# Summing weighted tiles from PSUM, rounding in PSUM, and an absolute value on ScalarE, in a four-stage convolution kernel

### What does this kernel compute?

```python
x = x + _L0_conv_ref(_gn(x), ...)   # Winograd convolution
x = x + _L1_conv_ref(_gn(x), ...)   # deformable convolution: offsets, bilinear samples, grouped 3x3
x = x + _L2_conv_ref(_gn(x), ...)   # four binary convolutions with batch norm, rounded activations
x = x + _L3_conv_ref(_gn(x), ...)   # convolution + edge term, channel attention
```

```python
def qhtanh(x):
    return jnp.clip(ste_round(jnp.clip(x, -10.0, 10.0) / HT_SCALE), -127.0, 127.0) * HT_SCALE
...
x_b1l0 = qhtanh(out01) + qhtanh(op1)
...
diff_v = xp[:, :, :-2, :] - xp[:, :, 2:, :]
edge_out = jnp.einsum('oc,bchw->bohw', W_edge, jnp.abs(diff_v))
```

### Which lines change?

In the slots of `SUMMED` the weighted tiles 2 and 3 are written back to PSUM, and the running sum in SBUF is added from there; the PSUM buffer is released by the addition instead of the multiplication. The affine output of binary convolutions 1 to 3 stays in PSUM, and the rounding reads it there in two halves; convolution 0 stays as it was. The absolute value of the edge term is taken by ScalarE. The waits follow.

```diff
             def affine(n, name, i):
...
-                    nc.scalar.activation(t_c[:, h * HALF:(h + 1) * HALF] if i < 4 else t_d[:, h * HALF:(h + 1) * HALF],
+                    half = slice(h * HALF, (h + 1) * HALF)
+                    nc.scalar.activation({0: t_c[:, half], 4: t_d[:, half]}.get(i, ps_c[:, h]),
                                          ps_c[:, h], ACT.Identity, bias=bn_bias[:, i:i + 1],
...
             def c_late(n, s):
+                if s == 21:
+                    act.wait_ge(c_dve.sem, c_dve.at(n, "edges"))
+                    nc.scalar.activation(t_d, t_d, ACT.Abs).then_inc(c_act.sem, 1)
...
-                hat_t = col_hat[s % 3][:, t]
-                v.tensor_tensor(hat_t, ps_r[:, (s + t) % 2], hat_t, ALU.mult).then_inc(tile_weighed, 1)
-
-            def sum_tiles(n, s, t):
-
-                hats = col_hat[s % 3]
-                dve.wait_ge(tile_weighed, (n * SLOTS + s) * WT + t + 1)
-                if t == 1:
-                    tiles_added[0] = chain.add(v.tensor_tensor(hats[:, 0], hats[:, 0], hats[:, 1], ALU.add))
+                hat_t, rows_t = col_hat[s % 3][:, t], ps_r[:, (s + t) % 2]
+                if t > 0 and s in SUMMED:
+                    chain.step(v.tensor_tensor(rows_t, rows_t, hat_t, ALU.mult))
+                    total = col_hat[s % 3][:, 0]
+                    dve.wait_ge(tile_weighed, tile)
+                    ins = v.tensor_tensor(total, total, rows_t, ALU.add)
                 else:
-                    chain.upto(tiles_added[0])
-                    v.tensor_tensor(hats[:, 0], hats[:, 0], hats[:, 2], ALU.add).then_inc(tiles_summed, 1)
-
-            tiles_added = [0]
+                    ins = v.tensor_tensor(hat_t, rows_t, hat_t, ALU.mult)
+                ins.then_inc(tile_weighed, 1)
...
+            def rounded_plus_psum(dst, rest):
+
+                for h in range(2):
+                    chain.add(v.tensor_scalar(ps_c[:, h], ps_c[:, h], M, M + 127.0, ALU.add, ALU.min))
+                chain.join()
+                for h in range(2):
+                    half = slice(h * HALF, (h + 1) * HALF)
+                    ins = stt(dst[:, half], ps_c[:, h], M - 127.0, rest[:, half], ALU.max, ALU.subtract)
+                    if h == 0:
+                        chain.add(ins)
+                return ins
...
-                    rounded_plus(tc_, tc_, dn)
+                    rounded_plus_psum(tc_, dn).then_inc(c_dve.sem, 1)
...
-                if at == (21, 2):
-                    chain.join()
-                    stt(td_, td_, -1.0, td_, ALU.mult, ALU.max).then_inc(c_dve.sem, 1)
...
-                for t in range(1 if s in SUMMED else WT):
-                    if s in SUMMED:
-                        pe.wait_ge(tiles_summed, n * len(SUMMED) + SUMMED.index(s) + 1)
-                    else:
-                        pe.wait_ge(tile_weighed, (n * SLOTS + s) * WT + t + 1)
+                    pe.wait_ge(tile_weighed, (n * SLOTS + s) * WT + (WT if s in SUMMED else t + 1))
...
+                            if q == 0 and s in LAST_ROUNDED and live(n - 1):
+                                pe.wait_ge(c_dve.sem, c_dve.at(n - 1, LAST_ROUNDED[s]))
```

More of the change, by code:

```diff
@@ L84 @@
          + [f"patch{j}" for j in range(NPATCH)] + ["coords", "hats"])
-C_DVE = ["moments2", "spread2", "norm2", "relu0", "down", "relu1", "relu2", "x3", "moments3", "spread3", "norm3", "edges",
+C_DVE = ["moments2", "spread2", "norm2", "relu0", "down", "read1", "relu1", "read2", "relu2", "read3", "x3", "moments3", "spread3", "norm3", "edges",
          "out"]
@@ L88 @@
         "conv3b", "mean3", "var3", "edgea", "edgeb", "squeeze", "excite"]
-LAST_READ = {8: "downb", 11: "conv1b", 14: "conv2b", 17: "conv3b", 23: "excite"}
+LAST_READ = {8: "downb", 23: "excite"}
+LAST_ROUNDED = {11: "read1", 14: "read2", 17: "read3"}
 C_ACT = ["std2", "conv0a", "conv0b", "downa", "downb", "conv1a", "conv1b", "conv2a", "conv2b", "conv3a", "conv3b",
-         "std3", "edgea", "edgeb", "squeeze", "excite"]
+         "std3", "edges", "edgea", "edgeb", "squeeze", "excite"]
 V_BIAS0, V_BIASD, V_GAMMA, V_BETA, V_MEAN, V_VAR, V_BIAS3, V_ATT2 = 0, 1, 2, 7, 12, 17, 22, 23
@@ L306, in build @@
         tile_weighed = sem("tile_weighed")
-        tiles_summed = sem("tiles_summed")
         dense_folded = sem("dense_folded")
@@ L1323, in c @@
                     chain.join()
-                    rounded_plus(tc_, tc_, dn)
+                    rounded_plus_psum(tc_, dn).then_inc(c_dve.sem, 1)
                 if at == (9, 2):
                     chain.join()
+                    dve.wait_ge(c_dve.sem, c_dve.at(n, "read1"))
                     chain.step(v.tensor_scalar(dn, tc_, 0.0, 127.0, ALU.max, ALU.min))
@@ L1334, in c @@
                     chain.join()
-                    rounded_plus(tc_, tc_, td_)
+                    rounded_plus_psum(tc_, td_).then_inc(c_dve.sem, 1)
                 if at == (12, 2):
                     chain.join()
+                    dve.wait_ge(c_dve.sem, c_dve.at(n, "read2"))
                     chain.step(v.tensor_scalar(st, tc_, 0.0, 127.0, ALU.max, ALU.min))
@@ L1345, in c @@
                     chain.join()
-                    rounded_plus(tc_, tc_, td_)
+                    rounded_plus_psum(tc_, td_).then_inc(c_dve.sem, 1)
                 if at == (15, 1):
                     chain.join()
+                    dve.wait_ge(c_dve.sem, c_dve.at(n, "read3"))
                     chain.step(v.tensor_scalar(tc_, tc_, 0.0, 127.0, ALU.max, ALU.min))
@@ L1366, in c @@
                     dve.wait_ge(c_dve.sem, c_dve.at(n, "norm3"))
-                    chain.add(v.tensor_tensor(rows(td_), rows_c[:, 0:RS, 0:W], rows_c[:, 2:RS + 2, 0:W],
-                                              ALU.subtract))
-                if at == (21, 2):
-                    chain.join()
-                    stt(td_, td_, -1.0, td_, ALU.mult, ALU.max).then_inc(c_dve.sem, 1)
+                    v.tensor_tensor(rows(td_), rows_c[:, 0:RS, 0:W], rows_c[:, 2:RS + 2, 0:W],
+                                    ALU.subtract).then_inc(c_dve.sem, 1)
                 if at == (23, 1):
@@ L1381, in slot @@
                         weigh_tile(n, s, q)
-                    if q > 0 and s in SUMMED and live(n):
-                        sum_tiles(n, s, q)
                     gathered_block(n, s, q)
@@ L1587, in c @@
                         conv_half(ps_c, h, w_edge_conv, 0, taps_c_rows, last=False)
-                    pe.wait_ge(c_dve.sem, c_dve.at(n, "edges"))
+                    pe.wait_ge(c_act.sem, c_act.at(n, "edges"))
                     for h in range(2):
```

### Where does the old version spend its time?

The page is one execution under the profiler, slowest core; times in us unless marked ns, Lnnn a source line. Parts: engine busy times, 40 slices in busy tenths (PEclk is TensorE's granted clock), DMA queues, the critical chain, the costliest instruction groups (busy, mean ns, idle before and its releaser), DMA issues.

```text
span 4328.9 us, 61705 instructions
## 1 busy us (share of the span) xinstructions
PE 4115.4 (95%) x21925; PEld 1924.0 (44%) x21925; DVE 3191.3 (74%) x6460; ACT 1827.2 (42%) x2008; POOL 3159.8 (73%) x3094
## 2 busy tenths in 40 slices
PE   2899999999999999999999999999999999999993
PEld 2444444444444444444444444444444444444441
DVE  4757787777877777787777877877787777877663
ACT  1344444444444434444444444444444444444431
POOL 1777777777777777777777777777777777777750
PEclk8899999999999999999999999999999999999996
DMA  4677787878878788887877878787887878878762
GB/s 111 216 234 245 238 263 220 265 227 248 256 235 263 227 250 258 245 256 229 261 233 246 270 233 261 223 251 249 245 258 232 258 234 253 260 237 258 240 194 64
DMA packets 480231, 1022.57 MB, mean 236 GB/s; under 512 B 262164, under 2 KB 298356, under 8 KB 475636
## 3 DMA queue, kind: packets, MB, share of 16 engines
q1 hardware_dynamic: 283252, 460.40, 34.7%
q10 hardware_dynamic: 98400, 356.97, 25.4%
q0 software_dynamic: 98304, 201.52, 16.5%
HBM read 862.19 MB, written 73.20 MB: 216 GB/s over the span
## 4 chain that ended last, share of the span: by engine, by line
PE 72%; DVE 13%; POOL 5%; issue 4%; DMA 3%; SPq 1%; ACTq 1%; ACT 1%; POOLq 0%; DVEq 0%
PE ps_r L1506 52%; PE ps_c L1492 5%; POOL ring L599 5%; PE ps_y L1521 4%; PE ps_a L1445 3%; DVE col_hat L1198 2%; PE ps_c L1535 2%; PE ps_a L1492 2%; DMA taps_c<-plane_act 1%; PE ps_y L1542 1%; DVE ps_w L1219 1%; DVE ring L1225 1%; PE ps_a L1483 1%; DVE ring L1221 1%; ACTq L793 1%
## 5 line engine op out<-in xcount | busy, mean ns | idle before, releaser
L599 POOL DMA_INDIRECT ring<-patch_table,idx_part x3072 | 3151.6, 1026 | 1031.6 <-issue 1019.6
L1506 PE MATMUL ps_r<-select,image 128*128 128x512 f32 x6912 | 3160.9, 602 | 21.1 <-DVE col_hat L1198 15.3
L1506 PEld LDWEIGHTS ps_r<-select,image 128*128 128x128 f32 x6912 | 1253.6, 190 | 1424.3 <-issue 1368.9
L1198 DVE TENSOR_TENSOR col_hat<-ps_r,col_hat 128x512 f32<-128x512 f32 x1152 | 790.6, 686 | 919.1 <-PE ps_r L1506 917.8
L649 ACT ACTIVATE select<-row_in,minus_row 128x1536 f32<-128x1536 f32 x384 | 604.8, 1575 | 1042.7 <-PE ps_r L1506 556.9
L651 ACT ACTIVATE select<-select,one_col 128x1536 f32<-128x1536 f32 x384 | 605.3, 1576 | 12.5
L668 ACT COPY samples<-ps_c 128x512 f32<-128x512 f32 x256 | 148.9, 582 | 655.8 <-PE ps_c L1535 655.8
L1219 DVE TENSOR_TENSOR ps_w<-ring,ps_w 128x384 f32<-128x384 f32 x512 | 284.8, 556 | 19.8 <-DMA ring<-patch_table,idx_part 15.2
L1225 DVE TENSOR_TENSOR ring<-ring,ps_w 128x384 f32<-128x384 f32 x512 | 280.3, 547 | 4.4
L1221 DVE TENSOR_TENSOR ring<-ring,ps_w 128x384 f32<-128x384 f32 x512 | 280.2, 547 | 0.0
L1521 PEld LDWEIGHTS ps_y<-col_hat,w_dense 128*32 128x32 f32 x6144 | 143.5, 109 | 297.5 <-issue 245.9
(11 more groups left out here) (233 smaller groups left out, 2588.9 us busy)
## 6 DMA issues: line engine op xcount, KB each, us to landing
col_hat<-coord_table SPq DMA_DIRECT2D x384, 768.0 KB
row_in<-coord_table ACTq DMA_DIRECT2D x384, 768.0 KB
ring<-patch_table,idx_part POOLq DMA_INDIRECT x3072
taps_c<-plane_act SPq DMA_DIRECT2D x135, 268.1 KB
coord_table<-wino ACTq DMA_DIRECT2D x64, 216.0 KB
taps_c<-xn_c ACTq DMA_DIRECT2D x96, 130.0 KB
taps_c<-xn_c SPq DMA_DIRECT2D x96, 130.0 KB
plane_act<-act_c SPq DMA_DIRECT2D x180, 65.0 KB
```

Of the source, the lines that this page charges most:

```text
L599: nc.gpsimd.indirect_dma_start(out=ring[j][:, h % 2, k, :], out_offset=None, in_=table, in_offset=bass.IndirectOffsetOnAxis(ap=idx_part[:, ...
L1198: v.tensor_tensor(hat_t, ps_r[:, (s + t) % 2], hat_t, ALU.mult).then_inc(tile_weighed, 1)
L1506: ins = mm(ps_r[:, (s + t) % 2], image[:, m, t], select[s % 2][:, m], start=(m == 0), stop=(m == PAIRS - 1))
```

### How long did it take before?

| | |
|---|---|
| median of 3 runs | 4324.02 us (4323.59 to 4336.19) |
| profiled execution, span | 4328.9 us |
| TensorE busy | 4115.4 us, 95% |
| VectorE busy | 3191.3 us, 74% |
| ScalarE busy | 1827.2 us, 42% |
| GpSimd busy | 3159.8 us, 73% |
| 3072 gathers on GpSimd | 3151.6 us busy, 1026 ns each, 1031.6 us idle ahead of them |
| chain that ended last | PE 72%, DVE 13%, POOL 5%, issue 4%, DMA 3% |

### Did it help?

The kernel now needs 0.56% more time.

The changed kernel took 4354.81 us (median of 4 runs, 4345.72 to 4356.15) against 4328.15 us before (4 runs beside it); the medians lie 27 us apart, and the ratio is 1.0056 with a 95% interval of 1.004 to 1.0072. The forecast of 4,304 us had the wrong direction, and the time lies outside its range.

A forecast was written before the change was run, and what follows sets the result against it. The prediction took TensorE (991.29 us busy of 1,000) and GpSimd as nearly full, VectorE as having slack. Of at most 114 us saved on gathers it took 20 us off, giving 4,304 us, range 4,268 to 4,336.

The forecast's parts named there:

- TensorE is the bottleneck and gains at most the little it waits: TensorE in steady stretches: idle 0.9%, about 35 us over 4,000 us; only the part from late gathers or sums goes.
- 20 us that VectorE is relieved of: Edge operations on VectorE: 16 of 1.23 us go away, 20 us set against 40 us more for the roundings.
- mostly inside its waits: VectorE's 48 roundings: 2.76 us instead of 1.92 us each, 40 us more, less 20 us for edges, mostly during VectorE's waits.
- gathers are held up by VectorE's additions of two SBUF tiles: GpSimd's gathers: 0.94 us undisturbed, 1.38 us when started inside such an addition, seemingly waiting until VectorE is done.
- the prediction's bound: GpSimd's gathers: at most 384 x 0.18 + 48 x 0.75 + 16 x 0.57 = 114 us saved by removing VectorE's operations.
- The sum: GpSimd's gathers: average delay by random start in a 1.33 us period, 0.18 us per 0.69 us operation, 114 us at most.
- 20 us of the gathers' saving would reach the end: Whole kernel: of at most 114 us saved on GpSimd little reaches the end; 20 us taken off the time.
- The prediction's strongest way to a loss: PSUM buffer of tiles 2 and 3 free 0.7 us later, a tenth of 384 tiles delayed, roundings 20 us: 4,350 us; slower 0.21.

### Why was the prediction wrong?

The main cause of the loss is the place of the edge's absolute value in ScalarE's order. Moved alone to ScalarE, behind the hat functions of the next slot, it made the kernel 0.60% slower (medians of 4356.16 us and 4332.88 us; the whole change made it 0.56% slower). With the whole change, but the same instruction placed ahead of those hat functions, the loss was 0.12% (4338.54 us and 4333.29 us). A second, smaller cause is the longer rounding of binary convolution 1: alone, it made the kernel 0.22% slower (4345.02 us and 4332.88 us).

- **That TensorE is the bottleneck and gains at most the little it waits** was right. It was busy for 991 us of 1,000 before. But a bound on the gain is no bound on the loss: here TensorE hardly rests, and each new wait became time.
- **The edge was counted as 20 us that VectorE is relieved of, and ScalarE's side was left out.** This is the main step that failed: ScalarE's side was put at nothing, without a reason. The absolute value got shorter (1.05 us on ScalarE, 1.23 us on VectorE), and ScalarE is busy for only 42%. But the kernel fixes ScalarE's order, and ahead of the absolute value stand stores to issue (one stood for 4.0 us) and then 3.2 us of hat functions. In one image of the changed kernel the differences lay ready for 4.7 us, and TensorE waited 1.30 us for what VectorE used to deliver in time; over the profile these waits are 12.3 us, and were 0.0 before. With only the edge moved, single waits went up to 3.8 us and came to 18.6 us in all, and behind the longest of them the granted clock was 0.51 for 3.4 us.
- **The longer roundings were to lie "mostly inside its waits"**, that is, to cost VectorE time and not the kernel. The size was about right: a rounding in PSUM is four operations of 0.69 us and took 2.60 us where 2.76 us was estimated, and VectorE is busy for 34 us more in all roundings, where 40 us was estimated. The place was not looked at, and for one rounding of the three the step failed. For convolution 1 the rounding stands ahead of the third tile of a slot whose folds TensorE takes one by one; the last fold then waits for VectorE, in 14 images for 7.8 us in all. With this rounding alone in PSUM the kernel took 0.22% more; with the other two in PSUM, and the sums, it took 4331.29 us against 4332.88 us. The Trainium skill, "VectorE: DVE Perf Modes", section "Why PSUM operands drop a tier", says that an fp32 operand in PSUM has no fast mode; the trace agrees, with 692 ns for 1024 elements in SBUF and 691 ns for 512 in PSUM, in the first operation of a rounding.
- **That gathers are held up by VectorE's additions of two SBUF tiles** was right: with the sums alone in PSUM they took 1008 ns instead of 1026 ns, with the whole change 1000 ns. The 236 gathers that began inside such an addition took 1.16 us in the mean; in the changed kernel the 213 that began inside an addition with one operand in PSUM took 0.96 us. The whole change saved 79 us of GpSimd's time, where the prediction's bound was 114 us. The sum let a gather wait for all that is left of an addition; the one from which it was read took 0.44 us more than 0.94 us, with 0.56 us of the addition left. The Trainium skill, "SBUF — State Buffer", section "Who interferes with whom", says that a VectorE instruction with two SBUF inputs contends with a GpSimd instruction that reads SBUF, and one with at most one such input outside the two-port modes does not; the trace agrees with that, with 1.16 us against 0.96 us.
- **That 20 us of the gathers' saving would reach the end** was wrong, and is a second step that failed. GpSimd idled 90 us more, most of it for the patch table (73.4 us, 5.6 us before) and behind VectorE (33.5 us, 6.1 us before). With the sums alone in PSUM, gathers saved 55 us, and the ratio was 0.9991 (0.9982 to 1.0), so between 8 us and nothing reached the end. Of the 51 us between the forecast of 4,304 us and the measured 4354.81 us, 20 us are this gain. That GpSimd showed hardly any wait before did not make it the engine that sets the pace: TensorE was as full, and relieving GpSimd did not let it go faster by an amount that shows.
- **The prediction's strongest way to a loss**, PSUM buffers held one addition longer (27 us for a tenth of 384 tiles) and 20 us for the longer roundings, gave 4,350 us, near the time, but by luck: half of the mechanism did not occur. With the buffers held longer and nothing else, nothing was lost; the longer rounding of convolution 1 cost 10 to 12 us. And 27 us and 20 us make 4,350 us only with the forecast's gain of 20 us taken off, which did not come either. The wait for ScalarE was not among the ways.

What stays open: the parts alone add up to 0.73% (0.60 + 0.22 - 0.09), the whole to 0.56%. The intervals allow that difference. The profiles, one execution of each, point to the edge: TensorE waited 18.6 us ahead of the edge's matmuls where the absolute value was moved alone, and 12.3 us in the changed kernel. Why the waits differ is not shown.

### What carries over to other kernels?

Before moving an operation to an engine with idle time, read from the timeline what that engine does at the moment when the operand is ready and what stands ahead in its order; a busy share of 42% says nothing of that moment, and here moving the same instruction a few places took the loss from 0.56% to 0.12%. Where one engine is 99% busy, price each longer or moved operation by the wait at its own place. Where two engines are both nearly full, relieve one of them alone and see whether the time follows or the engine only idles more.

### What did the runs show that had not been expected?

A wait of TensorE may cost more than it lasts. In the kernel with only the edge moved, after a wait of 3.76 us, the granted clock was 0.51 for 3.4 us in a stretch of the pipeline that otherwise ran at 1.00, and a row tile took 3.62 us instead of 2.84 us. In the same profile the clock also fell, to 0.50 for 3.3 to 6.8 us, at waits of 1.81, 2.28 and 3.38 us for the absolute value, and stayed at 1.00 behind one of 2.02 us. In the changed kernel it stayed at 1.00 behind the longest of these waits, 1.76 and 1.90 us. So the length of the wait alone did not decide it.

Issuing stores can hold ScalarE for long: in the profile of the changed kernel the 64 stores of the coordinates took 0.86 us each in the median and 4.0 us at the longest, and ScalarE did nothing else during them.
